# Two gated cross-attention layers with feed-forward blocks on one core: waits of the prologue rebuilt, silu left in PSUM, a norm on ScalarE, a value bias as a product, no shared gate

## The chip, the cores and the metric
One core of a Trainium2 chip runs the whole program. The metric is the device time of one execution in microseconds. Instructions go in order on five engines: TensorE (PE), VectorE (DVE), ScalarE (ACT), GpSimd (POOL) and SyncE (SP), which here only issues transfers. A wait is a semaphore count; an instruction behind a waiting one on its engine waits too.

## The reference
`x` has 1024 rows of 128, the context 6404 rows of 128. Four steps add to `x`:

```python
x = x + tanh(g_xattn[0]) * attention0(layernorm(x), ctx)           # q, k, v with biases bq, bk, bv; softmax
x = x + tanh(g_ffn[0])   * gated_cell(layernorm(x))                # 3 gates, tanh of the output
x = x + tanh(g_xattn[1]) * attention1(x, ctx, mask)                # layernorms of x, of ctx and of the result:
                                                                   #   q = ln_t(x) Wq + bq, k = ln_a(ctx) Wk + bk, v = ln_a(ctx) Wv + bv
                                                                   #   ln_p(softmax(mask(q k / sqrt 128)) v)
x = x + tanh(g_ffn[1])   * experts(x)                              # 32 routed experts (6 per row), 16 anchors (1 per row),
                                                                   #   one shared: silu(x g) * (x u) d; the shared one has weight 1
```

## The kernel before, in words
The 1024 rows are two halves of 512 queries (4 tiles of 128). The context is 51 tiles of 128 keys, in 13 groups of 4. The product of context and key weights is moved to the query side: keys are the context itself, scaled by 256 (`SPLIT`), and each float32 factor is split into two float16 parts, high and low, multiplied as high·high + high·low + low·high.

**Prologue (to about 60 us).** ScalarE scales context chunks into `v_f` (`full`, L517). POOL forms the difference of neighbouring groups (`diff`, L401). ScalarE casts it to the high part (`diff` on ScalarE, L524 and L527), POOL subtracts for the low part (`diff_low`, L412), and SP issues the transposing transfers of both parts into `c_key` (`turn_keys`, L290): group by group, high parts 5 groups ahead of low ones. Low-part buffers rotate by 3 and wait for the landing of 3 groups before. Meanwhile half 0's rows are normalised (`norm_a`, the root on POOL at L378, `norm_b` at L788), transposed on TensorE, multiplied with the joint weight `m0` and cast to `q_hi` (`query0`, L549 to L553). The joint weight and two bias columns come from one group of products, L1276 to L1278, behind five loads. `first_max` (L1266, L839) then multiplies query tiles with 13 groups of keys and takes maxima over them on VectorE; dummy products (`busy`, L1237) keep TensorE at work. Half 1's normalisation needs `nmr`, minus mean times root, which VectorE makes behind group 5 (L859) and ScalarE uses (L583). `shift(0, 0)` turns the maxima into `scr` (L979 to L988), and `first_shift` (L1317) adds it to the scores. TensorE's queue between `first_max` of group 12 and the shift: two `first_scores`, the bias columns of half 1 (L1252, L1253), one `any` product (L1552), 6 dummies. POOL's queue behind the low parts: `low_v` 0 and 1 (L394), a wait for the shift, `low_v` 2 and 3, the roots of `column(0)` (L386, L388).

**Attention, four phases** (layer 0 on half 0 and 1, layer 1 on half 0 and 1; 51 tiles each, 61 to 412 us). For each tile TensorE makes scores (L1336 to L1338), ScalarE exponentials twice, `p_hi` and `p_f` (L667, L668), VectorE or POOL `p_lo` (L883, L453), TensorE twelve value products (L1370 to L1372). The work between layers is interleaved by tables of tile numbers. Layer 1's tail is `post(h, i)`: transposed averages (0), ScalarE's copy with the gain of `ln_a` (1, L638), the value product (3, L1490), the value bias added (L1070), norm 6 or 8 (4, 5), gain and addition (6, 7), norm 7 or 9 (8, 10), transpose and split (12, 13), router logits and routing (13 to 20), coefficients transposed and copied to `cw_sb` (22, 21; L654). The value bias is first raised by `ln_a_b` times the value weights (L1058, L1486, L1062). For half 0 it runs inside the last phase (`POST_DVE`, `POST_PE`, `POST_ACT`), for half 1 inside the experts' loop (`MOE_PE`, `MOE_ACT`, `MOE_DVE`: chunk number to parts, behind that chunk's own work).

**Experts, 42 chunks** of 128 hidden columns (per half: 16 of routed experts, 4 of anchors, 1 of the shared one). TensorE makes gate and up products three chunks ahead (`gate_up`, L1519 to L1521) into three pairs of PSUM banks. ScalarE takes silu from the gate bank to `hid` (L722); VectorE multiplies `hid` with the coefficients (`t1`, L1176) and with the up product (`t2`, L1184); ScalarE casts the high part (L730), POOL subtracts for the low part (L489), TensorE adds the down products (L1531 to L1533). The coefficients go from `cw_sb` to memory and come back spread over partitions (SP, L338 to L352), in the groups of `CW_GROUPS`; the last group is the shared expert's row of ones. At the end of a half VectorE adds the result (L1190) and SP stores it.

The lines that carry the order around the change:

```python
        WARM = (11, 4, 6)
        MOE_PE = {3: 12, 4: 13, 11: 22}
        MOE_ACT = {4: 10, 5: 12, 6: 14, 12: 21}
        MOE_DVE = {1: (3, 4), 2: (5, 6, 7, 8), 3: (10,), 6: (15,), 7: (16,), 8: (17,), 9: (18,), 10: (19,), 11: (20,), 12: (13,)}
        CHUNKS = [(0, 8), (8, 24), (24, 40), (40, 50)]
```

## Time and profile before

| | us |
|---|---|
| three runs | 521.05, 515.33, 520.96 |
| median | 520.96 |
| the profiled execution, whole | 522.83 |
| its span, first to last instruction | 520.7 |

Busy in the span: TensorE 477.0 us (92%), VectorE 402.0 (77%), ScalarE 361.9 (70%), POOL 212.6 (41%). The mean granted TensorE clock is 0.980. A profile row names the source line, the engine, the operation, output and input tiles, how often it ran, and how long; "idle before" is time in which the engine stood still ahead of it, with what ended the wait. Matmuls overlap, so a TensorE row's duration can exceed its distance to the next. An engine's busy share says little where stages differ, so the rows below are taken stage by stage.

### The profile page before, as it was taken

How to read it: one execution, taken by the hardware profiler on the slowest of the kernel's cores; microseconds unless marked ns; L12 is line 12 of the kernel's file. 1: busy time of each engine (PE TensorE's matmuls, PEld its weight loads, DVE VectorE, ACT ScalarE, POOL GpSimd, SP SyncE). 2: the span in 40 equal slices, each digit the busy share in tenths (PEclk: the TensorE clock that was granted, in tenths of full speed). 3: DMA queues.
4: the chain of work that ended last, by engine and by line, in shares of the span. 5: the costliest groups of instructions: out<-in, count | busy, mean ns of one | idle time of the engine just before them, and what ended most of it. 6: DMA issues, size and time to landing. Idle time of an engine off the chain costs nothing.

```text
span 520.7 us, 11112 instructions
## 1 busy us (share of the span) xinstructions
PE 477.0 (92%) x4353; PEld 306.0 (59%) x4358; DVE 402.0 (77%) x875; ACT 361.9 (70%) x657; POOL 212.6 (41%) x203
## 2 busy tenths in 40 slices
PE   6949999999989999999999999899899879679996
PEld 3414566566666765566676556567577645346664
DVE  5799599988676759966897998688755586997764
ACT  2635589999877765568999557778799735265553
POOL 3895389899611135500102552011000044256554
PEclk8888999999999999999999999999999997999999
DMA  8664222233247000003000000000099000049700
GB/s 271 142 99 93 50 22 42 41 53 52 42 103 142 1 1 0 1 2 83 23 1 1 3 1 2 1 1 1 13 207 217 3 1 1 2 95 203 158 2 21
DMA packets 48453, 28.61 MB, mean 55 GB/s; under 512 B 35757, under 2 KB 41361, under 8 KB 48145
## 3 DMA queue, kind: packets, MB, share of 16 engines
q1 hardware_dynamic: 46336, 24.03, 23.0%
q10 hardware_dynamic: 2064, 3.88, 2.2%
q8 instruction: 34, 0.56, 0.5%
q14 instruction: 19, 0.15, 0.1%
HBM read 20.43 MB, written 0.79 MB: 41 GB/s over the span
## 4 chain that ended last, share of the span: by engine, by line
PE 64%; DVE 24%; ACT 6%; issue 3%; POOL 1%; DMA 1%; SPq 0%; POOLq 0%; ACTq 0%; DVEq 0%
PE acc L1370 6%; PE acc L1371 6%; PE acc L1372 6%; PE bk L1301 6%; PE sco L1336 6%; PE sco L1338 6%; PE sco L1337 6%; DVE p_lo L883 4%; DVE mx L887 3%; DVE mx L839 2%; ACT p_hi L667 2%; PE sco L1266 2%; PE sco L1520 2%; PE sco L1521 2%; PE sco L1519 2%
## 5 line engine op out<-in xcount | busy, mean ns | idle before, releaser
L883 DVE TENSOR_TENSOR p_lo<-p_f,p_hi 128x512 f16<-128x512 f32 x141 | 100.1, 723 | 43.3 <-ACT p_f L668 42.8
L887 DVE TENSOR_REDUCE mx<-bk 128x1 f32<-128x512 f32 (+1 forms) x156 | 97.0, 661 | 14.0 <-PE bk L1301 13.7
L453 POOL TENSOR_TENSOR p_lo<-p_f,p_hi 128x512 f16<-128x512 f32 x63 | 75.9, 1210 | 52.2 <-ACT p_f L668 52.2
L489 POOL TENSOR_TENSOR p_lo<-p_f,p_hi 128x512 f16<-128x512 f32 x42 | 48.9, 1165 | 107.3 <-ACT p_hi L730 107.3
L667 ACT ACTIVATE p_hi<-sco,ck 128x512 f16<-128x512 f32 (+1 forms) x102 | 70.5, 691 | 26.0 <-PE sco L1338 23.6
L667 ACT ACTIVATE p_hi<-sco 128x512 f16<-128x512 f32 (+1 forms) x102 | 60.9, 597 | 37.8 <-PE sco L1338 32.0
L1370 PE MATMUL acc<-h_val,p_hi 128*128 128x128 f16 (+1 forms) x408 | 73.6, 219 | 7.6 <-DVE p_lo L883 5.1
L1370 PE MATMUL acc<-c_val,p_hi 128*128 128x129 f16 (+1 forms) x408 | 74.6, 220 | 3.4 <-DVE p_lo L883 1.8
L1371 PE MATMUL acc<-c_val,p_hi 128*128 128x128 f16 (+1 forms) x408 | 74.5, 220 | 0.0
L1372 PE MATMUL acc<-c_val,p_lo 128*128 128x129 f16 (+1 forms) x408 | 74.4, 219 | 0.0
L1372 PE MATMUL acc<-h_val,p_lo 128*128 128x128 f16 (+1 forms) x408 | 73.5, 219 | 0.0
L1371 PE MATMUL acc<-h_val,p_hi 128*128 128x128 f16 (+1 forms) x408 | 73.5, 219 | 0.0
L668 ACT ACTIVATE p_f<-sco,ck 128x512 f32<-128x512 f32 (+1 forms) x102 | 70.2, 688 | 0.0
L668 ACT ACTIVATE p_f<-sco 128x512 f32<-128x512 f32 (+1 forms) x102 | 60.7, 595 | 0.0
L1370 PEld LDWEIGHTS acc<-h_val,p_hi 128*128 128x128 f16 (+1 forms) x408 | 39.8, 98 | 22.2 <-DVE p_lo L883 9.9
L378 POOL TENSOR_TENSOR lnrs<-lnve,mhalf 128x4 f32<-128x4 f32 x10 | 12.9, 1285 | 97.9 <-DVE lnve L783 61.4
L1370 PEld LDWEIGHTS acc<-c_val,p_hi 128*128 128x128 f16 (+1 forms) x408 | 39.5, 97 | 18.2 <-DVE p_lo L883 6.1
L1371 PEld LDWEIGHTS acc<-h_val,p_hi 128*128 128x128 f16 (+1 forms) x408 | 39.9, 98 | 9.8
L1371 PEld LDWEIGHTS acc<-c_val,p_hi 128*128 128x128 f16 (+1 forms) x408 | 39.6, 97 | 10.1 <-issue 0.3
L730 ACT CAST p_hi<-p_f 128x512 f16<-128x512 f32 x42 | 25.7, 613 | 22.7 <-DVE p_f L1184 22.7
L1372 PEld LDWEIGHTS acc<-c_val,p_lo 128*128 128x128 f16 (+1 forms) x408 | 40.0, 98 | 0.0
L1372 PEld LDWEIGHTS acc<-h_val,p_lo 128*128 128x128 f16 (+1 forms) x408 | 39.9, 98 | 0.0
(297 smaller groups left out, 1195.6 us busy)
## 6 DMA issues: line engine op xcount, KB each, us to landing
ctx_nat<-in_ctx_dram ACTq DMA_DIRECT2D x2, 1024.0 KB, 7.9
ctx_nat<-cw_rows SPq DMA_DIRECT2D x2, 1024.0 KB, 13.6
h_val<-cw_rows SPq DMA_DIRECT2D x2, 1024.0 KB, 15.2
ctx_nat<-cw_rows SPq DMA_DIRECT2D x2, 512.0 KB, 5.9
c_val<-cw_rows SPq DMA_DIRECT2D x2, 512.0 KB, 18.8
h_val<-cw_rows SPq DMA_DIRECT2D x2, 512.0 KB, 6.2
h_key<-cw_rows SPq DMA_DIRECT2D x2, 512.0 KB, 20.1
c_val<-cw_rows SPq DMA_DIRECT2D x4, 192.0 KB, 18.5
```

What stands on the lines that cost most here:

```text
L453: nc.gpsimd.tensor_tensor(p_lo[:, c % GRP, :], p_f[:, c % GRP, :], p_hi[:, c % GRP, :], ALU.subtract).then_inc(sem("p_low_pool"), 1)
L489: nc.gpsimd.tensor_tensor(p_lo[:, s, :], p_f[:, s, :], p_hi[:, s, :], ALU.subtract).then_inc(sem("hid_lo"), 1)
L667: nc.scalar.activation(p_hi[0:n, s, :], sco[0:n, s, :], ACT.Exp, scale=ATT_SCALE / PROD, bias=away)
L668: nc.scalar.activation(p_f[0:n, s, :], sco[0:n, s, :], ACT.Exp, scale=ATT_SCALE / PROD, bias=away).then_inc(sem("exps"), 1)
L883: V.tensor_tensor(p_lo[0:n, s, :], p_f[0:n, s, :], p_hi[0:n, s, :], ALU.subtract).then_inc(sem("p_low"), 1)
L887: V.reduce_max(mx[:, j, g:g + 1], bank[:, 0:n], axis=AX.X).then_inc(sem("mx"), 1)
L1301: T.matmul(bank[:, 0:n], qs[:, (ph + 1) % 2, j * D:(j + 1) * D], keys[:, 0, g * GRP:min(NT, g * GRP + GRP), :].rearrange("p t d -> p (t d) ...
L1336: T.matmul(sco[:, s, :], kk[:, 0, t, :], q_hi[:, h, :], start=bool(L) or c < GRP, stop=False, skip_group_check=True)
L1337: T.matmul(sco[:, s, :], kk[:, 0, t, :], q_lo[:, h, :], start=False, stop=False, skip_group_check=True)
L1370: T.matmul(out, hi, v_hi, start=t == 0 and q % 2 == 0, stop=False, skip_group_check=True)
L1371: T.matmul(out[:, 0:D], hi, v_lo, start=False, stop=False, skip_group_check=True)
L1372: last = T.matmul(out, lo, v_hi, start=False, stop=t == FULL, skip_group_check=True)
```

## The change
- **Prologue.** The bias columns are no longer in the first product group: they come behind `query0(0, 0)`, into another bank, with their own scaling on ScalarE. The second context chunk (16 tiles) is loaded as two of 8, in front of the second half of `x`; ScalarE scales chunk 1 ahead of the query. VectorE takes the statistics of context tiles 0 to 3 between `norm_a(0)` and `norm_b(0)`, and POOL begins its differences only when the normalised rows are done. `nmr` of half 1 is made by POOL in two instructions behind the root. TensorE's `weights` and `query0(1, ·)` come one group earlier; half 1's bias columns and the `any` product move from behind `first_max` to group 11; dummies go from (11, 4, 6) to (12, 6) and 4. All four first `low_v` wait for the shift. Two of the high parts move up on ScalarE. The product of two bias columns becomes a `tensor_scalar`.
- **Layer 1's tail.** `ln_a_b` is added in ScalarE's copy; the value bias is added by a product of ones with bias / 128 into the same PSUM group; norm 6 and 8 read PSUM. Norm 8 is applied by ScalarE (`nmr8`). For half 1 the parts move one to five chunks later.
- **Experts.** Silu is written back to its gate bank, and the coefficients are multiplied from there into `hid`; TensorE's gate product waits for that multiplication. For the shared expert silu goes to `hid` and no coefficient is loaded or multiplied.

The diff, cut to the changed lines and their neighbours, with twelve columns of indentation taken off where there are as many:

```diff
@@ -139,6 +139,7 @@
         nmr = sb("nmr", [128, QT])
+        nmr8 = sb("nmr8", [128, QT])
         neg1 = sb("neg1", [128, 1])
@@ -180,7 +181,7 @@
         return ap[:, t0 - lo:t0 - lo + n, :]
-        CW_GROUPS = [(0, 4, ME), (4, 8, ME), (12, 4, ME), (16, 3, MA), (19, 1, MA), (20, 1, D)]
+        CW_GROUPS = [(0, 4, ME), (4, 8, ME), (12, 4, ME), (16, 3, MA), (19, 1, MA)]
         cq = sb("cq", [128, HALVES, QT])
@@ -199,16 +200,16 @@
         AHEAD = 5
-        WARM = (11, 4, 6)
+        WARM = (12, 6)
         LOW_V = {4: 5, 6: 6, 11: 7, 15: 8, 22: 9, 26: 10, 29: 11, 31: 12}
...
         SPLIT0 = 4
-        MOE_PE = {3: 12, 4: 13, 11: 22}
-        MOE_ACT = {4: 10, 5: 12, 6: 14, 12: 21}
-        MOE_DVE = {1: (3, 4), 2: (5, 6, 7, 8), 3: (10,), 6: (15,), 7: (16,), 8: (17,), 9: (18,), 10: (19,), 11: (20,), 12: (13,)}
+        MOE_PE = {4: 12, 5: 13, 13: 22}
+        MOE_ACT = {3: 5, 5: 10, 6: 12, 7: 14, 15: 21}
+        MOE_DVE = {1: (4,), 2: (5,), 3: (6, 7, 8), 4: (10,), 7: (15,), 8: (16,), 9: (17,), 10: (18,), 11: (19,), 12: (20,), 17: (13,)}
         MOE_C = HALVES * MOE_T
@@ -239,7 +240,7 @@
 return 0, []
-        CHUNKS = [(0, 8), (8, 24), (24, 40), (40, 50)]
+        CHUNKS = [(0, 8), (8, 16), (16, 24), (24, 40), (40, 50)]
         COLUMNS = [(0, 8), (8, 20), (20, 36), (36, NT)]
@@ -345,10 +346,8 @@
                 rows = cw_dram[h, 0:NE, :].rearrange("(t e) q -> e t q", e=2)[e, t0:t0 + n, :]
-            elif w == MA:
+            else:
                 rows = cw_dram[h, NE:NE + NA, :].rearrange("(t e) q -> e t q", e=4)[e, t0 - 16:t0 - 16 + n, :]
-            else:
-                rows = cw_dram[h, NE + NA:NE + NA + 1, :]
             sp.dma_start(cw_tiles(h, t0, n)[e * w:(e + 1) * w], rows.unsqueeze(0).broadcast_to([w, n, QH])).then_inc(
@@ -412,17 +411,24 @@
                             d_hi[g][:, 0:n * D].rearrange("p (t d) -> p t d", t=n), ALU.subtract).then_inc(sem("d_lo"), 1)
+pool.wait_ge(sem("n0"), 1)
 for g in range(1, NG + 1):
...
         inv_root(1)
+        pool.wait_ge(sem("ln_inv"), 2)
+        nc.gpsimd.tensor_tensor(nmr[:, :], lnmv[:, 1, :, 0], lnrs[:, 1, :], ALU.mult).then_inc(sem("nmr_abs"), 1)
+        pool.wait_ge(sem("nmr_abs"), 1)
+        nc.gpsimd.tensor_scalar(nmr[:, :], nmr[:, :], -1.0, None, ALU.mult).then_inc(sem("nmr"), 1)
     if g >= AHEAD:
...
 for g in range(4):
-    if g == 2:
+    if g == 0:
         pool.wait_ge(sem("dg"), 1)
@@ -490,7 +496,7 @@
         inv_root(8)
-    if c == 3:
+    if c == 4:
         inv_root(9)
@@ -549,22 +555,25 @@
         act.wait_ge(sem("q0"), h + 1)
-        act.wait_ge(sem("m0"), 1)
+        act.wait_ge(sem("m0"), 2)
         nc.scalar.activation(q_hi[:, h, :], b7[:, :], ACT.Identity, bias=m0[:, D:D + 1]).then_inc(sem("q_hi"), 1)
+load(1)
 act.dma_start(xres[:, 1], xv[1]).then_inc(sem("in_x1"), 16)
-load(1)
+load(2)
 act.wait_ge(sem("in_c0"), 16)
...
 full(0)
-load(2)
+load(3)
 act.wait_ge(sem("m0_ps"), 1)
-nc.scalar.mul(m0[:, :], b7[:, 0:D + 2], SPLIT).then_inc(sem("m0"), 1)
+nc.scalar.mul(m0[:, 0:D], b7[:, 0:D], SPLIT).then_inc(sem("m0"), 1)
+full(1)
+query0(0, 0)
+act.wait_ge(sem("m0_ps"), 2)
+nc.scalar.mul(m0[:, D:D + 2], acc[:, 1, 0:2], SPLIT).then_inc(sem("m0"), 1)
 diff(1)
-query0(0, 0)
-full(1)
-load(3)
 query0(0, 1)
+load(4)
 for c in range(1, 7):
@@ -583,14 +592,14 @@
         last.then_inc(sem("n0"), 1)
-for c in range(3):
-    high(c)
+    if c in (3, 4):
+        high(c - 3)
 weights(0)
...
 query0(1, 0)
-high(3)
+high(2)
 query0(1, 1)
-for c in range(4, 7):
+for c in range(3, 7):
     high(c)
@@ -635,7 +644,14 @@
         act.wait_ge(sem("oT"), h + 3)
-        nc.scalar.mul(opT[:, :], b6[:, :], C["L1_xattn_ln_a_g"]).then_inc(sem("oT_sb"), 1)
+        nc.scalar.activation(opT[:, :], b6[:, :], ACT.Identity, scale=C["L1_xattn_ln_a_g"],
+                             bias=C["L1_xattn_ln_a_b"]).then_inc(sem("oT_sb"), 1)
+    elif i == 5:
+        act.wait_ge(sem("nmr8"), 1)
+        for q in range(QT):
+            last = nc.scalar.activation(nrm[:, q, :], b6[:, q * D:(q + 1) * D], ACT.Identity, scale=lnrs[:, 8, q:q + 1],
+                                        bias=nmr8[:, q:q + 1])
+        last.then_inc(sem("a_nrm"), 1)
     elif i == 10:
@@ -717,9 +733,12 @@
     act.wait_ge(sem("gate_m"), c + 1)
-    if c >= 3:
+    to = gate_bank(c)
+    if c % MOE_T == MOE_T - 1:
         act.wait_ge(sem("t2"), c - 2)
-    nc.scalar.activation(hid[:, c % 3, :], gate_bank(c), ACT.Silu, scale=1.0 / PROD).then_inc(sem("silu"), 1)
+        to = hid[:, c % 3, :]
+    nc.scalar.activation(to, gate_bank(c), ACT.Silu, scale=1.0 / PROD).then_inc(sem("silu"), 1)
 def high(c):
@@ -840,23 +859,21 @@
 norm_a(0, xres[:, 0])
+dve.wait_ge(sem("in_c0"), 16)
+stats(range(0, 4))
 norm_b(0, xres[:, 0], nrm, "n0")
-dve.wait_ge(sem("in_c0"), 16)
-stats(range(0, 8))
+stats(range(4, 8))
+marks(0)
 dve.wait_ge(sem("in_x1"), 16)
 norm_a(1, xres[:, 1])
-marks(0)
 dve.wait_ge(sem("in_bq"), 16)
 dve.wait_ge(sem("in_bk"), 16)
-V.scalar_tensor_tensor(bqbk[:, :], C["L0_xattn_bq"], SPLIT, C["L0_xattn_bk"], ALU.mult, ALU.mult).then_inc(sem("bqbk"), 1)
+V.tensor_scalar(bqbk[:, :], C["L0_xattn_bq"], C["L0_xattn_bk"], SPLIT, ALU.mult, ALU.mult).then_inc(sem("bqbk"), 1)
 query0(0, 0)
...
         query0(0, 1)
-    elif g == 5:
-        dve.wait_ge(sem("ln_inv"), 2)
-        V.scalar_tensor_tensor(nmr[:, :], lnmv[:, 1, :, 0], -1.0, lnrs[:, 1, :], ALU.mult, ALU.mult).then_inc(sem("nmr"), 1)
 def consts(part):
@@ -917,7 +934,7 @@
     last.then_inc(sem("o_nrm"), 1)
-POST_DVE = {1: (0,), 2: (2,), 3: (1, 3, 4), 5: (5, 6), 6: (7, 8), 8: (10,), 11: (13,), 13: (15,), 14: (16,),
+POST_DVE = {1: (0,), 2: (2,), 3: (4,), 5: (5, 6), 6: (7, 8), 8: (10,), 11: (13,), 13: (15,), 14: (16,),
             15: (17,), 16: (18,), 17: (19,), 18: (20,)}
@@ -1055,24 +1072,25 @@
     if i == 0 and h == 0:
-        V.tensor_scalar(avg[:, 0, :], ones[:, :], C["L1_xattn_ln_a_b"], None, ALU.mult).then_inc(sem("shift_rows"), 1)
+        V.tensor_scalar(R["L1_xattn_bv"], R["L1_xattn_bv"], 1.0 / D, None, ALU.mult).then_inc(sem("bv_part"), 1)
         link(V.tensor_scalar(R["L1_xattn_ln_p_b"], R["L1_xattn_ln_p_b"], tg[:, 1:2], None, ALU.mult))
-    elif i == 1:
-        dve.wait_ge(sem("bias_ps"), 1)
-        link(V.tensor_tensor(R["L1_xattn_bv"], R["L1_xattn_bv"], b7[:, 0:D], ALU.add))
     elif i == 2:
...
         link(last)
-    elif i == 3:
+    elif i == 4:
         dve.wait_ge(sem("o1_ps"), h + 1)
-        link(V.tensor_tensor(scr[:, :, :], rows_of(b6), over(R["L1_xattn_bv"]), ALU.add))
-    elif i == 4:
-        norm_a(6 + 2 * h, scr)
+        norm_a(6 + 2 * h, rows_of(b6))
+    elif i == 5 and h == 0:
+        norm_b(6 + 2 * h, rows_of(b6), nrm)
     elif i == 5:
-        norm_b(6 + 2 * h, scr, nrm)
+        dve.wait_ge(sem("ln_inv"), 9)
+        V.scalar_tensor_tensor(nmr8[:, :], lnmv[:, 8, :, 0], -1.0, lnrs[:, 8, :], ALU.mult, ALU.mult).then_inc(sem("nmr8"), 1)
     elif i == 6:
+        if h:
+            dve.wait_ge(sem("a_nrm"), 1)
         link(V.scalar_tensor_tensor(nrm[:, :, :], nrm[:, :, :], tg[:, 1:2], over(R["L1_xattn_ln_p_g"]), ALU.mult, ALU.mult))
@@ -1173,11 +1191,15 @@
             dve.wait_ge(sem(f"cw_in{h}_{k}"), 16 * (D // w))
-    V.tensor_tensor(hid[:, c % 3, :], hid[:, c % 3, :], cw_tiles(h, t, 1)[:, 0, :], ALU.mult).then_inc(sem("t1"), 1)
+    if t == MOE_T - 1:
+        return
+    if c >= 3:
+        dve.wait_ge(sem("t2"), c - 2)
+    V.tensor_tensor(hid[:, c % 3, :], gate_bank(c), cw_tiles(h, t, 1)[:, 0, :], ALU.mult).then_inc(sem("t1"), 1)
 def t2(c):
-    dve.wait_ge(sem("t1"), c + 1)
+    dve.wait_ge(sem("t1"), c + 1 - (c + 1) // MOE_T)
     dve.wait_ge(sem("up"), c + 1)
@@ -1242,12 +1264,13 @@
         pe.wait_ge(sem("t0_sb"), h + 1)
-        pe.wait_ge(sem("m0"), 1)
+        pe.wait_ge(sem("m0"), 1 + h)
         T.matmul(b7[:, :], m0[:, 0:D], opT[:, :], start=True, stop=True).then_inc(sem("q0"), 1)
...
             pe.wait_ge(sem("bqbk"), 1)
+            pe.wait_ge(sem("m0"), 2)
         for q in range(QT):
@@ -1271,26 +1294,34 @@
 busy(WARM[0], acc[:, 0, :])
-for s in ("in_q", "in_k0", "in_bq", "in_bk", "in_id"):
+for s in ("in_q", "in_k0", "in_id"):
     pe.wait_ge(sem(s), 16)
-T.matmul(b7[:, 0:D], wraw[:, 0, :], wk0[:, :], start=True, stop=True)
-T.matmul(b7[:, D:D + 1], wk0[:, :], C["L0_xattn_bq"], start=True, stop=True)
-T.matmul(b7[:, D + 1:D + 2], wraw[:, 0, :], C["L0_xattn_bk"], start=True, stop=True).then_inc(sem("m0_ps"), 1)
+T.matmul(b7[:, 0:D], wraw[:, 0, :], wk0[:, :], start=True, stop=True).then_inc(sem("m0_ps"), 1)
 busy(WARM[1], acc[:, 0, :])
 query0(0, 0)
-busy(2, acc[:, 0, :])
+pe.wait_ge(sem("in_bq"), 16)
+pe.wait_ge(sem("in_bk"), 16)
+T.matmul(acc[:, 1, 0:1], wk0[:, :], C["L0_xattn_bq"], start=True, stop=True)
+T.matmul(acc[:, 1, 1:2], wraw[:, 0, :], C["L0_xattn_bk"], start=True, stop=True).then_inc(sem("m0_ps"), 1)
+busy(1, acc[:, 0, :])
 query0(0, 1)
...
 for g in range(NG + 1):
-    first_max(g, acc[:, 0, :] if g < 9 else b7[:, :] if g < 12 else b6[:, :])
+    if g == 11:
+        pe.wait_ge(sem("w_out"), 2)
+    first_max(g, b7[:, :] if 7 < g < 11 else acc[:, 0, :])
     if g == 1:
         query0(0, 2)
-    elif g in (8, 9):
-        weights(g - 8)
-    elif g in (10, 11):
+    elif g in (7, 8):
+        weights(g - 7)
+    elif g in (9, 10):
         pe.wait_ge(sem("q_lo"), 1)
-        query0(1, g - 10)
+        query0(1, g - 9)
+    elif g == 11:
+        query0(1, 2)
+        pe.wait_ge(sem("any"), 1)
+        T.matmul(b6[:, 4:5], ones[:, :], small[:, 8:9], start=True, stop=True).then_inc(sem("any_ps"), 1)
 def max_mm(ph, c, g, j):
@@ -1398,7 +1429,7 @@
         T.matmul(b7[:, D + 1:D + 2], cent[:, :], Z1, start=True, stop=True).then_inc(sem("m1_ps"), 1)
-POST_PE = {0: 0, 1: 1, 2: 3, 9: 12, 11: 13, 20: 22}
+POST_PE = {0: 0, 2: 3, 9: 12, 11: 13, 20: 22}
 def main(ph):
@@ -1481,13 +1512,13 @@
         transp4(b6, scr, "oT")
-    elif i == 1 and h == 0:
-        pe.wait_ge(sem("shift_rows"), 1)
-        T.matmul(b7[:, 0:D], avg[:, 0, :], wv1[:, :], start=True, stop=True).then_inc(sem("bias_ps"), 1)
     elif i == 3:
         pe.wait_ge(sem("oT_sb"), 3 + h)
+        pe.wait_ge(sem("bv_part"), 1)
         for q in range(QT):
-            last = T.matmul(b6[:, q * D:(q + 1) * D], opT[:, q * D:(q + 1) * D], wv1[:, :], start=True, stop=True)
+            o = b6[:, q * D:(q + 1) * D]
+            T.matmul(o, ones[:, :], R["L1_xattn_bv"], start=True, stop=False)
+            last = T.matmul(o, opT[:, q * D:(q + 1) * D], wv1[:, :], start=False, stop=True)
         last.then_inc(sem("o1_ps"), 1)
@@ -1511,8 +1542,10 @@
         pe.wait_ge(sem("x3_lo"), h + 1)
-    if c >= 3:
+    if c >= 3 and (c - 3) % MOE_T == MOE_T - 1:
         pe.wait_ge(sem("silu"), c - 2)
+    elif c >= 3:
+        pe.wait_ge(sem("t1"), c - 2 - (c - 2) // MOE_T)
     for w, out, done in ((moe_g, gate_bank(c), "gate_m"), (moe_u, up_bank(c), "up")):
@@ -1547,11 +1580,7 @@
 first_scores(1)
-query0(1, 2)
-pe.wait_ge(sem("any"), 1)
-T.matmul(b6[:, 4:5], ones[:, :], small[:, 8:9], start=True, stop=True).then_inc(sem("any_ps"), 1)
-pe.wait_ge(sem("w_out"), 2)
-busy(WARM[2], acc[:, 0, :])
+busy(4, acc[:, 0, :])
 pe.wait_ge(sem("dg"), 1)
```

## Rows read from the trace of the kernel before

**Rows 1.** Timeline of VectorE, prologue: start us, duration us, line, operation, idle before.
```profile
7.75 2.05 DVE L788 TENSOR_SCALAR nrm<-xres,lnmv,lnrs 128x128 f32<-128x128 f32 x4 [1.20 <-POOL lnrs L378]
17.21 4.61 DVE L839 TENSOR_REDUCE mx<-sco 128x2 f32<-128x1024 f32 x4
22.82 2.36 DVE L839 TENSOR_REDUCE mx<-sco 128x2 f32<-128x1024 f32 x2 [1.00 <-PE sco L1266]
31.95 6.27 DVE L859 SCALAR_TENSOR_TENSOR nmr<-lnmv,lnrs 128x4 f32<-128x4 f32 x1
54.87 0.87 DVE L988 TENSOR_SCALAR scr<-ident,small 128x128 f32<-128x128 f32 x4
60.40 0.69 DVE L883 TENSOR_TENSOR p_lo<-p_f,p_hi 128x512 f16<-128x512 f32 x1 [4.65 <-ACT p_f L668]
```

**Rows 2.** Timeline of POOL, 31 to 39 us.
```profile
31.44 1.27 POOL L401 TENSOR_TENSOR h_key<-h_val 128x512 f32<-128x512 f32 x1
...
37.06 1.15 POOL L412 TENSOR_TENSOR p_lo<-h_key,p_f 128x512 f16<-128x512 f32 x1
```

**Rows 3.** Timeline of SP, the last seven transposes.
```profile
41.58 9.05 SPq L290 DMA_TRANSPOSE c_key<-p_lo  x7
```

**Rows 4.** Line L290, the 26 transposes: time from issue to landing.
```profile
DMA to landing us min/median/max: 2.3/2.5/7.8
```

**Rows 5.** Timeline of ScalarE, prologue.
```profile
17.35 1.13 ACT L527 CAST p_f<-h_key 128x512 f16<-128x512 f32 x2
59.18 0.60 ACT L667 ACTIVATE p_hi<-sco 128x512 f16<-128x512 f32 x1 [3.68 <-PE sco L1317]
```

**Rows 6.** Timeline of TensorE, prologue.
```profile
9.05 0.77 PE L1276 MATMUL bk<-wk,hid 128*128 128x128 f32 x2 [3.11 <-DMA cols<-in_L_xattn_bk_dram]
58.04 1.02 PE L1317 MATMUL sco<-scr,ones 128*128 128x512 f32 x2
```

**Rows 7.** Busy time by stretch: length, five engines, granted clock, DMA share, GB/s.
```profile
39.50:44.00 4.50, 4.49 (x14) 1.68 (x15) 3.90 (x4) 3.66 (x6) 1.79 (x2) 0.62 0.44 89
430.00:440.00 10.00, 9.50 (x66) 6.28 (x66) 5.60 (x16) 5.77 (x13) 4.16 (x4) 0.73 0.00 1
470.00:480.00 10.00, 10.00 (x97) 6.46 (x95) 7.08 (x11) 5.69 (x11) 5.80 (x5) 1.00 1.05 202
```

**Rows 8.** Timelines of VectorE and POOL, first attention phase, one meeting.
```profile
97.56 1.60 DVE L883 TENSOR_TENSOR p_lo<-p_f,p_hi 128x512 f16<-128x512 f32 x1
97.46 1.16 POOL L448 TENSOR_TENSOR h_val<-ctx_nat,h_val 128x512 f16<-128x512 f32 x1
```

**Rows 9.** Timeline of VectorE, experts, half 1's tail and routing.
```profile
418.62 0.69 DVE L1070 TENSOR_TENSOR scr<-bk,rows 128x512 f32<-128x512 f32 x1 [1.00 <-PE bk L1490]
422.33 2.05 DVE L788 TENSOR_SCALAR nrm<-scr,lnmv,lnrs 128x128 f32<-128x128 f32 x4 [0.17 <-POOL lnrs L378]
428.91 0.16 DVE L1085 SCALAR_TENSOR_TENSOR nmr<-lnmv,lnrs 128x4 f32<-128x4 f32 x1 [0.17 <-POOL lnrs L378]
438.65 1.59 DVE L1176 TENSOR_TENSOR hid<-hid,ctx_nat 128x512 f32<-128x512 f32 x1
```

**Rows 10.** Timeline of ScalarE, experts.
```profile
429.29 1.64 ACT L642 ACTIVATE nrm<-xres,nmr,lnrs 128x128 f32<-128x128 f32 x4
459.09 0.58 ACT L654 COPY cw_sb<-bk 64x512 f32<-64x512 f32 x1 [2.83 <-PE bk L1220]
510.64 0.60 ACT L722 ACTIVATE hid<-sco 128x512 f32<-128x512 f32 x1 [0.86 <-PE sco L1521]
512.61 0.60 ACT L722 ACTIVATE hid<-acc 128x512 f32<-128x512 f32 x1 [0.86 <-PE acc L1521]
```

**Rows 11.** Timeline of TensorE, half 1's value product.
```profile
417.53 1.05 PE L1490 MATMUL bk<-wv,opT 128*128 128x128 f32 x8
```

**Rows 12.** DMA issues of the last 58 us: size each, median us to landing.
```profile
h_val<-cw_rows SPq DMA_DIRECT2D x2, 1024.0 KB, 15.2
```

**Rows 13.** Timeline of POOL, the last chunk.
```profile
515.38 1.15 POOL L489 TENSOR_TENSOR p_lo<-p_f,p_hi 128x512 f16<-128x512 f32 x1 [0.44 <-ACT p_hi L730]
```

## The prediction, made before the changed kernel ran

> **What bounds the kernel now.** I read the granted clocks and busy times by stretch first, then the chain of waits, then each engine's timeline in the two places that the diff touches: the 60 us before the attention loop, and the experts' loop. The attention loop between them is bound by TensorE, ScalarE and VectorE in turn, and the diff leaves it nearly alone.
>
> The prologue is a race of two chains. VectorE takes 26 first maxima of some 1.15 us from 17.21 on and then builds the shift, ready at 54.87 + 0.87 = 55.74 [rows 1]. SP issues 26 key transposes; nearly all follow one another without a gap, and the last seven end at 41.58 + 9.05 = 50.63 [rows 3]. In VectorE's chain stands a 4-element instruction, `nmr`, that took 6.27 us, from 31.95 to 38.22 [rows 1]; its like in the experts took 0.16 [rows 9]. POOL is busy all that time, with six large instructions end to end, the first at 31.44, the last ending at 38.21 [rows 2]: `nmr` ends as POOL falls idle. TensorE starves behind it, and its clock is granted at 0.62 from 39.5 to 44 [rows 7]. At the other end TensorE holds the ready shift up: it runs bias columns and dummy products until 58.04 [rows 6], 2.3 us after 55.74. The first `p_lo` comes at 60.40 [rows 1].
>
> In the experts TensorE is full from 470 on [rows 7], and chunks follow at 1.97 us, the interval of the last two silus, 510.64 to 512.61 [rows 10]. Before some 460 VectorE bounds: it carries half 1's attention tail and the routing, from 418.62 [rows 9] to the coefficients that ScalarE copies at 459.09 [rows 10], and TensorE falls to a granted 0.73 between 430 and 440 [rows 7].
>
> **The change, part by part.**
> *`nmr` moves to POOL.* VectorE loses 6.27 us and keeps nothing; POOL gets two 4-element instructions and two waits for itself behind the root. SP paces the pair of POOL's large instructions (1.27 + 1.16 [rows 2], against 2 x 9.05 / 7 = 2.6 of SP [rows 3]), so some of that hides. I take 6.2.
>
> *The end of the prologue.* The bias columns and the `any` product move ahead of group 12, the dummies fall from 6 to 4: the 2.3 us go. Columns within the loop cost what they cost at group 1, where VectorE idled 1.00 us [rows 1]. Net 1.3.
>
> *The start.* TensorE waited until 9.05 for the last small column load, 3.11 us of idleness [rows 6]; now the large product waits for the weights alone and the columns come later. VectorE's normalisation met POOL and took 2.05 us for four instructions, where four like ones at 54.87 took 0.87 [rows 1]; POOL now starts behind it. The second context load is cut to 8 tiles, and its scaling moves ahead of the query. Against this: POOL's first difference comes some 1 us later (behind the normalisation); the statistics of 4 tiles go ahead of it, hidden in its 1.20 us wait for the root [rows 1]; and one transpose took 7.8 us to land [rows 4]. I read it as the first, issued at about 6 us under the context loads, so the first keys land near 13.7 in any case, and maxima begin near 14.4 instead of 17.21: 2.8 us. ScalarE's cast pair that sets off the unbroken run of transposes, at 17.35 [rows 5], stands behind the query and one scaling and should come between 12.6 and 14.6. I take 2.8 for both chains; ends 0 and 4.7.
>
> *POOL's low values.* All four now wait for the shift, where two did. At 1.15 us each [rows 2] and with the root behind them they keep POOL busy for some 6.5 us after the shift; the first `p_lo`, with both inputs in SBUF, is due 2.4 us after it. If it waits for one POOL instruction, as one did at 97.56 (1.60 instead of 0.69, beside POOL's of 97.46 [rows 8]), at most 1.15; I take 0.6. Ends: nothing, and 4.1 to the end of the train.
>
> *Sum of the prologue.* VectorE's chain: 60.4 - 6.2 - 1.3 - 2.8 = 50.1 for the first `p_lo`. It must also follow the last landing: last issue near 49.4, 2.5 us later [rows 4] is 51.9, minus 2.8 is 49.1. VectorE's chain is the later one by 1.0; with the 0.6 it is 50.7, a gain of 9.7. What is late next are the transposes. ScalarE's other work (norm, weights, high halves) moves within a queue that idled 3.68 us before the first exponential [rows 5]; it costs nothing while that lasts.
>
> *Half 0's tail, in the last attention phase.* The bias as a product adds as many passes as stand there, eight for 1.05 us [rows 11]; VectorE saves an addition, 0.69 in its like at 418.62 [rows 9], and a small one, TensorE the old bias product. Product, statistics, root: +1.0 - 0.7. The attention loop has other limits beside it: 0, ends -0.5 and +1.
>
> *Half 1's tail.* The same +0.3. The normalisation goes from VectorE, 2.05 us with POOL in it [rows 9], to ScalarE, where four such took 1.64 [rows 10]. The chain does not shorten, but VectorE does one chunk's two products in its shadow, so one chunk more is done when the routing ends, worth 1.97 us in the full stretch. Less the 0.3: 1.6.
>
> *Silu stays in PSUM.* VectorE's gate then has one input in SBUF. The blocked one at 438.65 took 1.59 instead of 0.69 [rows 9], one more lost about 0.3: 1.2 us. Gates blocked later lie under TensorE. The price in PSUM: no ScalarE instruction of this trace writes there; VectorE's addition at 418.62 reads PSUM in 0.69, like a gate from SBUF. I take nothing; the slower end is a rival below. TensorE's gate product now waits for VectorE's gate, not for silu; the bank is asked for three chunks, 5.9 us, later, and in the routing stretch the up product waited for the later instruction already: nothing.
>
> *No shared product.* Chunks 20 and 41 lose 0.69 us on VectorE and a 256 KB transfer. Only the last counts: the final cast comes 0.7 earlier, but POOL, idle 0.44 before the last chunk [rows 13], can use 0.4 of it.
>
> *The routing, one chunk later.* ScalarE's copy of the coefficients goes from chunk 12 to 15. I put it 2.7 us later than 459.09 [rows 10], while chunks run 2.7 earlier. The second group, 15.2 us to landing [rows 12], then lands near 480.8, and chunk 25 can take it until about 481. It just holds; a miss costs up to 2 us.
>
> Experts together: 1.6 + 1.2 + 0.4 = 3.2; with a full clock between 430 and 440 some 2 more, with late coefficients 2 less.
>
> Total 9.7 + 3.2 = 12.9. The profiled execution took 522.83 (span 520.7): 509.9. The median shown, 520.96, is 1.9 below it: 508.
>
> **A rule against this sum.** The row shows a wait of 6.27 us, past five starts of POOL instructions. The Trainium skill, page "SBUF — State Buffer", section "SBUF: two separate sides", lets the engine that starts first keep the shared port pair for its whole instruction, the other being blocked until then; by that `nmr` would wait 0.8 us, the rest of the instruction of 31.44. The trace disagrees in this row, and agrees at 97.56. What the rule makes of the time is the third rival.
>
> **The rivals.**
> 1. *No earlier start.* The second context load or the first keys land late and both chains begin where they did. For it: that landing of 7.8 us. Gain 12.9 - 2.8 = 10.1: 510.9.
> 2. *POOL's train starves the first `p_lo`*, as it starved `nmr`, until the port is idle. Against it: the row of 97.56. It costs 4.1 instead of 0.6: 511.6.
> 3. *The 6.27 us are an accident of some executions.* The usual wait is the rest of one POOL instruction, and removing it is worth 0.8. For it: one of the three runs, 515.33, lies 5.6 below the others. Against: two of three don't. Gain 12.9 - 5.4: 513.5.
> 4. *The experts' gain is eaten*: coefficients late, or POOL's lock meets the routing's other two-input instructions instead of the gates: 511.2.
> 5. *Slower.* ScalarE's silu into PSUM is slow, 42 times. It takes 0.60 now, with 0.86 idle before it in each chunk [rows 10]. Beyond 1.46 it bounds the 29 chunks of the full stretch; at 1.46 + 12.9 / 29 = 1.9 all gain is gone, at 2.3 the time is 508 + 24 = 532. Nothing in the trace excludes it; the nearest row, a PSUM read, shows no surcharge. The Trainium skill, page "ScalarE: Activation LUTs", section "Step-by-step: what each stage is for", calls PSUM ScalarE's lower-latency destination; no row here shows it.
>
> **How the numbers follow.** Forecast 0.52 (504 to 511 by its bounds), no earlier start 0.12, starved `p_lo` 0.14, accident 0.11, experts eaten 0.08, slower 0.03. The range 503 to 514.5 takes in the first five but for their outer edges. A measurement of this kernel tells about 2%, 10.4 us, from no change: the border is at 510.5. Faster by more: four fifths of the forecast's own 0.52, and a third of the 0.45 of cases that lie 0.4 to 3 us beyond the border: 0.57. Within 2%: 0.40. Slower: 0.03.
>
> **What would show it.** Right: no hole in the first maxima, a full clock at 40 us, the shift's product within 0.1 us of the shift, the first `p_lo` near 50.7, the transposes' end near 47.8, no gate over 0.75 us, silu at 0.6, TensorE full from about 458. Wrong: maxima that wait for keys all along, a first `p_lo` of several us, TensorE waiting at chunk 21 or 25, or a new idle stretch with a fallen clock anywhere before 60 us.

## The result: 515.88 us, a gain of 0.7 %, and the profile after

The changed kernel took 515.88 us in the median of 20 runs (513.01 to 521.37); the kernel before, run beside it, took 521.00 (515.29 to 524.78). The ratio is 0.9928, with a 95 % interval of 0.9902 to 0.9955: a gain clear of the noise, 5.1 us by the medians and 2.3 to 5.1 by the interval, and within the 2 % that count as no change. The ratios, here and below, are estimated from the runs within 1.5 % of their kernel's fastest and so need not be the quotient of the medians. The forecast was 508.0, range 503 to 514.5.

The profiled execution after took 513.01 us (span 511.1), the fastest of the 20. The one before took 522.83, above its median. So the two traces lie 9.8 apart where the medians lie 5.1 apart: nearly half of what this pair shows is not what the change is worth.

In the prologue the pair moved nearly as forecast. VectorE's timeline after (start us, duration us, engine, line, operation, idle before):

```profile
7.76 1.12 DVE L807 TENSOR_SCALAR nrm<-xres,lnmv,lnrs 128x128 f32<-128x128 f32 x4
11.24 0.26 DVE L839 TENSOR_SCALAR ck<-mask_i 128x51 f32<-128x51 int32 x1 [1.17 <-DMA mask_i<-in_mask_BxS_ik_dram]
15.40 4.67 DVE L858 TENSOR_REDUCE mx<-sco 128x2 f32<-128x1024 f32 x4 [1.48 <-PE sco L1289]
47.50 0.87 DVE L1005 TENSOR_SCALAR scr<-ident,small 128x128 f32<-128x128 f32 x4
50.89 3.07 DVE L900 TENSOR_TENSOR p_lo<-p_f,p_hi 128x512 f16<-128x512 f32 x2 [2.51 <-ACT p_f L684]
```

The normalisation met nobody (1.12 for 2.05 in [rows 1]). `nmr` is gone from this engine, the shift is ready at 48.37, and the first `p_lo` starts at 50.89, against 60.40 before and 50.7 forecast. TensorE takes the shift at once, and the last seven transposes end at 46.92 (50.63 in [rows 3]); TensorE's and SP's timelines:

```profile
48.43 1.12 PE L1348 MATMUL sco<-scr,ones 128*128 128x512 f32 x2
37.73 9.19 SPq L291 DMA_TRANSPOSE c_key<-p_lo  x7
```

But the two `p_lo` take 3.07 together instead of 1.38. GpSimd's timeline shows what stands beside them, the four low values in one train:

```profile
48.46 4.96 POOL L393 TENSOR_TENSOR c_val<-h_val,c_val 128x512 f16<-128x512 f32 x4 [3.25 <-DVE scr L1005]
```

**Where the 9.5 us went.** The second exponential of every tile (one line of the kernel) starts at the same distance from its neighbours in both traces almost everywhere, so one view gives the gain along the kernel. That line before, then after (duration min/median/max ns, first and last start us):

```profile
L668 ACT ACTIVATE p_f<-sco x102: 570/592/629, 59.7 to 237.3; 128x512 f32<-128x512 f32 x100, 4x512 f32<-4x512 f32 x2
L668 ACT ACTIVATE p_f<-sco,ck x102: 662/681/774, 238.7 to 409.5; 128x512 f32<-128x512 f32 x100, 4x512 f32<-4x512 f32 x2
```

```profile
L684 ACT ACTIVATE p_f<-sco x102: 569/592/629, 50.2 to 229.7; 128x512 f32<-128x512 f32 x100, 4x512 f32<-4x512 f32 x2
L684 ACT ACTIVATE p_f<-sco,ck x102: 662/680/776, 231.1 to 403.6; 128x512 f32<-128x512 f32 x100, 4x512 f32<-4x512 f32 x2
```

The first starts 9.5 earlier, the last of layer 0 7.6, the last of all 5.9, and the end 9.6. Tile by tile, 1.05 is lost between tiles 3 and 4 (the interval is 2.89 instead of 1.84), 0.82 between tiles 6 and 7 (2.98 instead of 2.16), then under 0.1 over some 150 tiles, then 1.7 net in the last phase. There the two stretches by the same measure, after and then before (length, busy time of five engines, granted clock):

```profile
330.00:334.00 4.00, 3.52 (x23) 2.71 (x24) 3.16 (x8) 0.88 (x3) 0.00 (x0) 0.57 0.00 0
```

```profile
338.00:342.00 4.00, 3.95 (x47) 3.25 (x48) 3.41 (x8) 2.31 (x4) 0.00 (x0) 1.00 0.00 0
```

In both traces TensorE had been idle for 1.70 us ahead of this, behind the averages; the granted clock fell to its lower level, 1.2 GHz, in one and not in the other.

**The experts.** With silu in PSUM every gate of the 40 takes 0.67 to 0.69; before, six took 0.92 to 1.59 (one of them in [rows 9]), 2.2 us in all. Silu itself (min/median/max ns) is no slower into PSUM than into SBUF, 582 against 594 within this kernel:

```profile
L741 ACT ACTIVATE sco<-sco x28: 577/582/609, 405.7 to 501.5; 128x512 f32<-128x512 f32 x28
L741 ACT ACTIVATE hid<-acc x2: 591/594/598, 460.4 to 503.5; 128x512 f32<-128x512 f32 x2
```

The lowered clock of 430 to 440 [rows 7] is gone:

```profile
430.00:440.00 10.00, 8.54 (x74) 4.87 (x72) 9.46 (x40) 4.21 (x8) 3.87 (x4) 1.00 0.01 2
```

At chunks 24 to 26 the silus are 11.2 us earlier than before, 5.3 of it won since the attention's end. Then VectorE and ScalarE show this:

```profile
470.00 0.74 DVE L1212 SCALAR_TENSOR_TENSOR xres<-bk,small,xres 128x512 f32<-128x512 f32 x1
475.01 0.69 DVE L1198 TENSOR_TENSOR hid<-sco,h_val 128x512 f32<-128x512 f32 x1 [4.27 <-issue]
```

```profile
453.61 0.58 ACT L670 COPY cw_sb<-bk 64x512 f32<-64x512 f32 x1 [1.28 <-PE bk L1242]
476.46 0.62 ACT L749 CAST p_hi<-p_f 128x512 f16<-128x512 f32 x1 [3.93 <-DVE p_f L1206]
```

The gate of 475.01 is chunk 25's, the first that needs the second group of coefficients. It stands idle for 4.27 us, and afterwards the gain is 9.1: 2.1 lost.

### The profile page after: what moved, and what is told of

Read it like the earlier page. It is cut to its first block, busy times and chain, and to the rows that moved or that the text cites. A ratio compares the mean times of both kernels' runs of the same rounds, so it can differ in the third digit from the quotient of the medians.

```text
span 511.1 us, 11132 instructions
## 1 busy us (share of the span) xinstructions
PE 474.2 (93%) x4372; PEld 305.2 (60%) x4372; DVE 390.6 (76%) x866; ACT 363.1 (71%) x662; POOL 213.2 (42%) x205
## 4 chain that ended last, share of the span: by engine, by line
PE 62%; DVE 23%; ACT 6%; issue 3%; DMA 3%; POOL 1%; SPq 0%; POOLq 0%; ACTq 0%; DVEq 0%
PE acc L1401 7%; PE acc L1402 6%; PE acc L1403 6%; PE bk L1332 6%; PE sco L1367 6%; PE sco L1368 6%; PE sco L1369 6%; DVE p_lo L900 5%; DVE mx L904 3%; DVE mx L858 2%; ACT p_hi L683 2%; ACT p_f L684 2%; DMA cols<-in_L_xattn_bk_dram 2%; PE sco L1289 1%; PE bk L1564 1%
## 5 line engine op out<-in xcount | busy, mean ns | idle before, releaser
L900 DVE TENSOR_TENSOR p_lo<-p_f,p_hi 128x512 f16<-128x512 f32 x141 | 102.7, 742 | 42.0 <-ACT p_f L684 41.6
L904 DVE TENSOR_REDUCE mx<-bk 128x1 f32<-128x512 f32 (+1 forms) x156 | 97.0, 661 | 14.0 <-PE bk L1332 13.7
L1401 PEld LDWEIGHTS acc<-c_val,p_hi 128*128 128x128 f16 (+1 forms) x408 | 39.5, 97 | 19.1 <-DVE p_lo L900 7.2
## 6 DMA issues: line engine op xcount, KB each, us to landing
h_key<-cw_rows SPq DMA_DIRECT2D x2, 512.0 KB, 19.1
```

Source lines behind the costliest of these rows:

```text
L900: V.tensor_tensor(p_lo[0:n, s, :], p_f[0:n, s, :], p_hi[0:n, s, :], ALU.subtract).then_inc(sem("p_low"), 1)
L904: V.reduce_max(mx[:, j, g:g + 1], bank[:, 0:n], axis=AX.X).then_inc(sem("mx"), 1)
L1401: T.matmul(out, hi, v_hi, start=t == 0 and q % 2 == 0, stop=False, skip_group_check=True)
```

## The experiments

What follows rests on this table of profiled executions, read from the timelines. *First* and *third* are the starts of the first and third first maximum, *p_f* that of the first second exponential; *3-4* and *6-7* the intervals between tiles; *silus* the time from ScalarE's table load ahead of the first silu to the last silu but one; *pause* the interval between the silus of chunks 26 and 27 (the expectations count the table load as the first silu, and so call them 27 and 28). All in us.

| kernel | nmr | first | third | p_f | 3-4 | 6-7 | silus | pause |
|---|---|---|---|---|---|---|---|---|
| before | 6.27 | 17.2 | 19.5 | 59.7 | 1.84 | 2.16 | 100.4 | 2.0 |
| e1, before again | 6.50 | 15.3 | 17.5 | 59.2 | 1.85 | 2.15 | 100.3 | 2.0 |
| e2, nmr on GpSimd | - | 17.2 | 19.5 | 53.7 | 1.84 | 2.97 | 100.3 | 2.0 |
| e5, prologue alone | - | 16.3 | 19.3 | 51.8 | 2.90 | 2.98 | 100.7 | 2.0 |
| e14, the same again | - | 14.8 | 19.1 | 51.5 | 2.90 | 2.97 | 100.7 | 2.0 |
| e10, e2 with probes | - | 18.0 | 20.3 | 56.7 | 1.84 | 2.96 | 100.7 | 2.0 |
| e13, tails alone | 6.85 | 15.4 | 17.7 | 58.9 | 1.85 | 2.16 | 99.0 | 4.9 |
| e11, experts alone | 0.77 | 18.6 | 20.9 | 55.0 | 1.85 | 2.16 | 96.6 | 2.0 |
| e6, tails and experts | 0.77 | 17.4 | 19.6 | 53.8 | 1.84 | 2.15 | 97.4 | 5.2 |
| after | - | 15.4 | 17.7 | 50.2 | 2.89 | 2.98 | 97.2 | 5.0 |
| e3, after again | - | 16.7 | 20.0 | 52.5 | 2.89 | 2.98 | 97.5 | 5.3 |
| e4, nmr on VectorE | 0.49 | 17.5 | 20.7 | 53.6 | 2.89 | 2.97 | 98.2 | 5.4 |
| e7, low values split | - | 15.6 | 18.0 | 51.2 | 1.84 | 2.96 | 98.1 | 5.4 |
| e8, coefficients split | - | 14.5 | 18.8 | 51.2 | 2.90 | 2.97 | 95.1 | 2.0 |
| e9, both mends | - | 17.7 | 21.7 | 54.6 | 1.84 | 2.97 | 95.8 | 2.0 |
| e12, mends and dummies | - | 16.1 | 18.7 | 51.1 | 1.84 | 2.97 | 95.2 | 2.0 |

**The kernel before, again.** No edit.

> The kernel before once more, for a second profiled execution and the clock of each run. Its runs lie in two groups, 515.3 to 518.5 and 520 to 524.8. Theory A, the stall of the 4-element nmr is 6.27 us in every execution and the groups come from half-clock stretches of TensorE (each 3.4 or 6.8 us long): nmr again takes 5.5 to 7 us here, and the runs of the low group have a mean granted clock nearer 1.0 than those of the high group. Theory B, the stall comes and goes: nmr takes under 1.2 us in some execution, and then the first p_lo comes near 55 instead of 60.4.

Median 521.68 of 12 runs. `nmr` took 6.50 again, so both profiles of this kernel have the stall. The rest of theory A fell: runs at 515.3 and at 521.3 have the same mean clock, 0.986 and 0.987, so the clock alone does not make the two groups. Over all runs of the kernel before in these comparisons, 117, 34 lie at or below 518.5 and 83 at or above 519.7; the groups' medians are 516.2 and 521.8, 5.7 apart.

**Only nmr moved.**

```
-  dve: scalar_tensor_tensor(nmr, lnmv, -1.0, lnrs, mult, mult)
+  pool: tensor_tensor(nmr, lnmv, lnrs, mult); tensor_scalar(nmr, nmr, -1.0, mult)
```

> The kernel before with the one instruction nmr moved to GpSimd (two small ones there), nothing else. Theory A (the stall is in every execution, and all of it is on the path): the hole in the first maxima is gone, the first p_lo comes at 54.2 instead of 60.4, the time is 521 - 6.2 = 514.8 in the median and the low group falls to 509. Theory B (it comes and goes): the median falls to 515, the low group stays at 515. Theory C (something else takes the place): the first p_lo is later than 55.5, waiting for keys or for TensorE, and the median is 517 to 521.

Median 517.08 of 12, all but one run (614, at a mean granted clock of 0.748) between 514.9 and 519.0; ratio 0.9962 (0.9924 to 1.0000). In this profile the first second exponential comes 5.9 earlier than in the first one, and the first `p_lo` at 54.45, which A and B both allow. But the low end did not move (514.78 to 514.89): the upper group went into the lower one. That is theory B, the stall comes and goes, though the median is 2 above the 515 that B gave.

**The kernel after, again.**

> The kernel after once more. The profiled execution was the fastest of twenty, 2.9 us under the median. Theory A: the median run loses its 2.9 us to one or two more half-clock stretches of TensorE (a 6.8 us stretch costs up to 3.4 us of products); then a profiled execution near 516 shows such a stretch, with a mean clock of 0.993, and no other new wait. Theory B: it loses them to a wait that the profiled one did not have, in the first maxima or at chunk 25 of the experts.

Median 515.53, ratio 0.9927 (0.9889 to 0.9966). This execution, at 515.64, is a median one, and its `p_f` is 2.3 later than in the first profile. TensorE's and VectorE's timelines of it, and a stretch of it as in [rows 7]:

```profile
15.61 1.01 PE L1289 MATMUL sco<-c_key,q_hi 128*128 128x512 f16 x2 [3.54 <-DMA c_key<-p_f]
19.35 0.60 PE L1289 MATMUL sco<-c_key,q_hi 128*128 128x512 f16 x2 [0.38 <-DMA c_key<-p_f]
```

```profile
16.66 1.23 DVE L858 TENSOR_REDUCE mx<-sco 128x2 f32<-128x1024 f32 x1 [2.93 <-PE sco L1289]
18.37 1.23 DVE L858 TENSOR_REDUCE mx<-sco 128x2 f32<-128x1024 f32 x1 [0.48 <-PE sco L1289]
```

```profile
15.00:19.00 4.00, 3.35 (x8) 1.02 (x8) 1.86 (x2) 2.99 (x5) 4.00 (x4) 0.57 0.91 190
```

The first group's keys land later, at 15.5 instead of 14.6, and TensorE, idle 3.54 us for them, then runs at a granted 0.57, so the second maximum follows in 1.7 us instead of 1.14. That is the stretch of theory A, but it costs nothing in the end: at 19.35 TensorE has caught up and waits again, for the keys of the second group. They landed at 19.30 here and at 17.02 in the first profile, and these 2.3 us are the whole delay of the third maximum and of `p_f`: theory B. The profile of e8, further down, has the same hole at full clock, and larger. TensorE's timeline of it:

```profile
18.13 0.60 PE L1289 MATMUL sco<-c_key,q_hi 128*128 128x512 f16 x2 [2.33 <-DMA c_key<-p_f]
```

In the kernel before TensorE's first key product waits for the query and not for keys, and the keys of the second group, issued at 11.3, land within 2.8 us; in the kernel after, issued at 11.4, they take 5.6 (TensorE's timeline before, then that one issue before and after, with the time to landing):

```profile
16.56 0.61 PE L1266 MATMUL sco<-c_key,q_hi 128*128 128x512 f16 x2 [0.35 <-ACT q_hi L553]
c_key<-p_f SPq DMA_TRANSPOSE x1, 2.8
c_key<-p_f SPq DMA_TRANSPOSE x1, 5.6
```

**nmr back on VectorE, all else as after.**

> The kernel after with nmr back on VectorE, behind the sixth first maximum, as before. Theory A (the stall is whole and on the path): nmr takes 5 to 7 us, the first p_lo comes near 56.5 instead of 50.9 and the median is 516 + 6 = 522. Theory B (it comes and goes, or the GpSimd placement does not matter): nmr takes under 1.2 us, the median stays within 1 us of 516.

Median 517.36, ratio 0.9982 (0.9942 to 1.0022), 1.8 slower than the kernel after beside it, with intervals that overlap. `nmr` took 0.49 in the profile, theory B, with a median 1.4 above 516; here it is issued 1.6 us before GpSimd's train ends, so it could lose no more than that, and this run is no test of the long stall.

**Only the prologue; only the tails and experts.** The hunks of the diff ahead of the attention loop, and the others.

> The kernel before with the edits ahead of the attention loop alone (start order, waits of the first product, nmr on GpSimd, columns within the loop of first maxima, low values behind the shift); tails and experts as before. Theory A (the parts add up): the first exponential comes between 50 and 53 instead of 59.2 to 59.7, the interval between the exponentials of tiles 3 and 4 is 2.89 instead of 1.84 and that of tiles 6 and 7 is 2.97 instead of 2.16, and the median is 521.5 - 5.7 = 515.8. Theory B (the prologue's gain is worth less in most executions because its maxima begin up to 2 us later than in the profiled one): 517 to 518, with the first maximum after 16.5. Rival: it does more alone, 513, since the experts' part meets it badly.

> The kernel before with the edits of the two attention tails and of the experts alone; the prologue as before, with nmr on VectorE. Theory A (the parts add up): silu 25 is some 5 us earlier against silu 0 than before, then chunk 28's silu comes 5 us after chunk 27's because the second group of coefficients lands late, 2.1 us are lost there, and the median is 521.5 - 3.2 = 518.3. Rival: without the prologue's shift the coefficients are in time, 516.2. Rival: the experts' part gives nothing in most executions, 521.

The prologue alone: 518.54 of 11, ratio 0.9959 (0.9915 to 1.0003). The intervals of 2.90 and 2.98 are its own and `p_f` comes at 51.8, as theory A has it, but the median is 2.7 above A's and 0.5 above B's. The first maximum comes at 16.3. The others alone: 518.41 in the median, in two groups, five runs from 511.4 to 516.7 and seven from 518.4 to 519.7. That is the 518.3 of theory A. Its ratio of 0.9891 (0.9844 to 0.9938) flatters it; the medians, 518.41 and 521.53, stand at 0.994. The pause of 5.2 is there without the new prologue, so the late coefficients come of the tails and experts. Its prologue is that of before, instruction for instruction, and `nmr` took 0.77 (VectorE's timeline):

```profile
32.12 0.77 DVE L868 SCALAR_TENSOR_TENSOR nmr<-lnmv,lnrs 128x4 f32<-128x4 f32 x1
32.80 3.47 DVE L848 TENSOR_REDUCE mx<-sco 128x2 f32<-128x1024 f32 x3
```

with GpSimd's train beside it just as unbroken:

```profile
31.59 1.27 POOL L400 TENSOR_TENSOR h_key<-h_val 128x512 f32<-128x512 f32 x1
32.81 1.16 POOL L411 TENSOR_TENSOR p_lo<-h_key,p_f 128x512 f16<-128x512 f32 x1
33.92 1.27 POOL L400 TENSOR_TENSOR h_key<-h_val 128x512 f32<-128x512 f32 x1
```

It was issued 0.53 us into a GpSimd instruction and ended with it. In [rows 1, 2] it was issued 0.51 into the same one and waited for five more. Same code, same place, 0.77 or 6.27: this shows what e1 and e2 left open. The later edits do not decide it, as e11 has 0.77 too and e13 6.85. And the profiled executions fall as the groups do: the three with the long stall took 520.45 to 523.78, these two 514.84 and 515.15, of which 3 to 4 are the gain of the experts' edits in them.

**The two mends.** GpSimd waits for the shift behind two low values instead of ahead of four; and the second group of coefficients comes in halves.

```
-  if g == 0: pool.wait_ge(sem("dg"), 1)
+  if g == 2: pool.wait_ge(sem("dg"), 1)

-  CW_GROUPS = [(0, 4, ME), (4, 8, ME), (12, 4, ME), ...
+  CW_GROUPS = [(0, 4, ME), (4, 4, ME), (8, 4, ME), (12, 4, ME), ...
```

> The kernel after, with GpSimd's wait for the shift put back behind the first two of its four low values. Theory A (the train of low values holds up the first p_lo): the first p_lo takes 0.7 instead of 1.5, the interval of the exponentials of tiles 3 and 4 falls from 2.89 to 1.84, and the median is 515.7 - 1.05 = 514.6. Rival: GpSimd's first two low values meet the two-input work that builds the shift, the shift comes up to 2 us later and nothing or less than nothing is left, 516 to 517.

> The kernel after, with the second group of coefficients (eight tiles, 2 x 1024 KB) split in two groups of four tiles, so that chunk 25 waits for half as much. Theory A (late coefficients stop the experts at chunk 25): the first half lands some 4 us earlier than 475.0, the pause between the silus of chunks 27 and 28 (5.0) falls to 2 to 2.6, and the median is 515.7 - 2.1 = 513.6. Rival: the pause is not the transfer but the result of half 0 or the bank; it stays at 5 and the median at 515.7. Rival: SP issues two transfers more, 1.3 us, and a later group comes late; 514.5 to 516.

The first: 514.21 of 6, ratio 0.9870 (0.9830 to 0.9910). VectorE's timeline with a step of the shift and the two first `p_lo`, and GpSimd's with the low values:

```profile
47.14 0.95 DVE L1001 SCALAR_TENSOR_TENSOR small<-small,cq 128x4 f32<-128x4 f32 x1
51.91 0.69 DVE L900 TENSOR_TENSOR p_lo<-p_f,p_hi 128x512 f16<-128x512 f32 x1 [2.51 <-ACT p_f L684]
53.24 0.69 DVE L900 TENSOR_TENSOR p_lo<-p_f,p_hi 128x512 f16<-128x512 f32 x1 [0.64 <-ACT p_f L684]
```

```profile
45.80 2.27 POOL L393 TENSOR_TENSOR c_val<-h_val,c_val 128x512 f16<-128x512 f32 x2
49.48 2.28 POOL L393 TENSOR_TENSOR c_val<-h_val,c_val 128x512 f16<-128x512 f32 x2 [1.40 <-DVE scr L1005]
```

Two run ahead of the shift, the other two end at 51.76, before the first `p_lo`, and the interval of 2.89 is 1.84 again. The 2.96 of tiles 6 and 7 stays. The rival showed itself as well, in this one profile: the step of the shift at 47.14 met the second low value and took 0.95 instead of 0.16, and the shift came 0.8 later against the last maximum; in e9 and e12, with the same edit, it did not. The second: 513.35 of 5, ratio 0.9835 (0.9792 to 0.9877). The pause is gone and chunk 25's gate waits for nothing:

```profile
469.63 0.74 DVE L1212 SCALAR_TENSOR_TENSOR xres<-bk,small,xres 128x512 f32<-128x512 f32 x1
470.29 0.68 DVE L1198 TENSOR_TENSOR hid<-sco,h_val 128x512 f32<-128x512 f32 x1
```

So the 4.27 were the transfer, and it is worth the 2.1 expected. The pause fell to the regular 1.97.

**Both mends, and with dummies.** Last: `busy(2)` ahead of the first key products becomes `busy(12)`.

> The kernel after with both mends of the last experiments together: the shift's wait behind the first two low values, and the second group of coefficients in two halves. Theory A (they add up, 1.2 and 2.1): 515.7 - 3.3 = 512.4 in the median, with 508 to 509 in the best executions. Rival: one of them takes up what the other sets free, 513.5 to 514.

> As the kernel with both mends, and ten more dummy products on TensorE (2.1 us) ahead of the first key products, where it is idle for 2.6 to 3.5 us. Theory A (the half-clock stretch at 15 us, seen in half of the profiled executions of the new prologue, costs 1 us and comes of that idleness): no such stretch, the first two intervals of first maxima at 1.14, and the median 0.3 to 1.0 below that of both mends. Rival: the dummies delay the first key products and it is 0 to 1 slower.

Both mends: 512.11 of 6, ratio 0.9853 (0.9807 to 0.9900). They add up, 512.4 having been expected. With dummies: 511.38 of 6, ratio 0.9855 (0.9799 to 0.9911); the stretch at 15 us stayed at full clock,

```profile
15.00:19.00 4.00, 2.81 (x12) 1.22 (x14) 2.70 (x3) 3.11 (x5) 4.00 (x4) 1.00 1.05 274
```

but it did so without dummies in the kernel after and in e7, e8 and e14 too, the second group's keys landed at 18.0 here and at 20.6 in e9, and six runs do not tell 0.7 us from nothing. Either version beats both kernels: the one before by 1.5 %, the one after, which did not run beside them, by some 0.7 %, by the medians.

**What makes the stall.**

> The kernel before with nmr on GpSimd, and behind the first maxima of each of ten groups two probes on VectorE of 128 x 4 elements, written to a tile that nobody reads: one with a single input in SBUF (tensor_scalar), then one with two (the form of nmr). Theory A (a two-input instruction waits until GpSimd's unbroken train ends): the first probe of two inputs takes 5 to 20 us, until GpSimd's first gap, the single-input ones stay at 0.15 to 0.3. Theory B (it waits for the rest of one GpSimd instruction): every two-input probe takes 0.15 to 1.3 us. Theory C (which of the two it is is decided anew each time VectorE asks, by how the next GpSimd instruction stands): both kinds are seen among the ten.

Of the ten pairs of probes, each behind a group's maxima, six fell into GpSimd's train and four behind it. Those that waited, and two of two inputs in the train that did not:

```profile
22.54 0.85 DVE L863 TENSOR_SCALAR probe<-lnrs 128x4 f32<-128x4 f32 x1
23.30 0.23 DVE L864 SCALAR_TENSOR_TENSOR probe<-lnmv,lnrs 128x4 f32<-128x4 f32 x1
28.44 1.25 DVE L864 SCALAR_TENSOR_TENSOR probe<-lnmv,lnrs 128x4 f32<-128x4 f32 x1
31.94 0.15 DVE L864 SCALAR_TENSOR_TENSOR probe<-lnmv,lnrs 128x4 f32<-128x4 f32 x1
34.35 1.12 DVE L864 SCALAR_TENSOR_TENSOR probe<-lnmv,lnrs 128x4 f32<-128x4 f32 x1
```

None took over 1.25: theory B for this execution. The two-input probes of 28.44 and 34.35 started 0.05 us into a GpSimd instruction and waited until it ended; the four that did not wait started within 0.02 us of a hand-over from one GpSimd instruction to the next. The long stall did not show itself, and one single-input probe waited 0.85. What decides between one instruction and the whole train I did not find.

**The experts' edits alone; the tails' alone.**

> The kernel before with the edits of the experts alone (silu into PSUM, its waits, no product for the shared expert); the routing's schedule and both tails as before. To be read against the 100.4 us between the first and the last silu before, and 98.1 with coefficients late by 2.1 in the kernel with tails and experts. Forecast's terms: gates 1.2 and the last product 0.4, so 99.2 between the silus and coefficients in time (no pause behind chunk 27). Rival: without the moved schedule nothing is gained, 100.4; rival: it is all of the gain, 96 to 98.

> The kernel before with the edits of the two attention tails and the moved schedule of the routing alone: value bias by full products, statistics on PSUM, half 1's normalisation on ScalarE; silu, gates and the shared product as before. Read against 100.4 us from the first to the last silu before, 96.6 with the experts' edits alone and 97.4 with both. The forecast's term: one chunk more done during the routing, 1.6 gained, 98.8. Rival: the later coefficients stop chunk 25 here too, a pause of 4 to 5 us behind chunk 27 and 2.1 lost, 100.9. Rival: with silu still in SBUF the gates are blocked as before and the schedule gives nothing: 100.4, coefficients in time.

The experts' edits: 96.6, 3.8 gained and coefficients in time, where 1.2 had been expected between the silus: the second rival. How much of it is gates and how much the clock, which no longer falls at 423 to 435 us, these runs do not part. The tails' edits: 99.0 with the pause of 4.9, so 1.4 gained, net of the 2.1 of the pause; that this lies by the expected 98.8 is luck, as no pause was in that. On top of the experts' edits they lose 0.8 (97.4 for 96.6), and with the coefficients split they gain 0.8 to 1.5 (95.8, 95.2 and 95.1 in e9, e12 and e8).

**The prologue alone, again.**

> The kernel with the prologue's edits alone once more. Four of its eleven runs lay at 522.7 to 523.9, the other seven at 515.7 to 520.4, although nmr is on GpSimd. Theory A (a wait of some executions elsewhere in the new prologue or the old tails): again a quarter or more of the runs above 522, and the profile, if it falls there, shows a VectorE instruction of two inputs that takes over 2 us. Theory B (chance): no run above 522, median 516.5 to 518.

Median 518.84 of 12, none over 521.4; ratio 0.9993 (0.9952 to 1.0035). The four runs at 523 did not come back, and no wait stood out in the profile: B, though the median is 1 above its range. Over both, 23 runs, the median is 518.8, no better than the 517.1 of `nmr` moved alone. Against the kernel before beside it the prologue gained 3.0 and 1.5 by the medians, `nmr` alone 4.4.

## Why the prediction was wrong

The direction was right, the size was not: 12.9 forecast, 5.1 measured. Term by term:

- **nmr, 6.2.** The mechanism, a wait for GpSimd's train, was right where it occurs, and the term over-sized, as one execution was taken for the kernel. Where it stalls, `p_f` comes at 59.2 to 59.7 and 58.9, mean 59.3; where it does not or is moved (e2, e6, e11), mean 54.2. So 5.1 in some 83 of 117 runs, and nothing in the others: 3.6 (e2, which moves `nmr` alone, gained 3.9 in the mean of its runs without the one at 614, and 4.4 in the median). The third rival named this, priced it for all executions instead of a share, and gave it 0.11. Its evidence, the one run of three at 515.33, was in the numbers shown. This miss is 2.6.
- **The start, 2.8.** This step failed outright. The old prologue's third maximum comes at 17.5 to 20.9 in six profiles, mean 19.1, the new one's at 17.7 to 21.7 in nine, mean 19.3. The forecast put the maxima 0.7 behind the first keys' landing near 13.7 and let the others follow without a hole. The first keys landed at 13.8 to 16.5, and the first maximum is 0.8 earlier in the mean. The hole is the second group's keys: issued at 11.2 to 11.9, they land at 17.0 to 20.6 in eight of the nine, and the third maximum starts 0.7 later in seven of these and 1.1 in e9; in the old order they landed at 14.1 to 15.6, before TensorE asked. Only in e5, where they landed at 15.6, does the lowered clock at 15 us hold the third maximum up. Which of the moved loads delays these keys no run separates. The 17.21 that the 2.8 were counted from was also one draw: in the old order TensorE waits for the query, and the first maximum comes at 15.3 to 18.6. The first rival was right, with its worth of 2.8.
- **The end of the prologue, 1.3.** Right and under-sized. Against e2, from the last maximum to `p_f` it is 4.25 for 7.1, and the columns in the loop cost 1.1 (28.2 from third to last maximum, for 27.1): 1.8 net.
- **The low values, 0.6.** The train holds up two `p_lo`, 0.8 and 0.95, and tile 4 comes 1.05 later (e7). Within its bounds and under-sized by 0.5; the second rival's 4.1 never came.
- **Not foreseen: 0.82 at tiles 6 and 7.** In every kernel with `nmr` on GpSimd or the new prologue, e2 included, in none of the others. GpSimd's and VectorE's two-input work meets there in another order: in the trace after, a low value of 1.61 and a `p_lo` of 1.67 together, ahead of GpSimd's `p_lo`.
- **Half 0's tail, 0.** Held: over tiles 3 to 11 of the last phase e4 and e9, at full clock, take 14.9 us for 14.8 before. The 1.7 lost there in the pair of traces are, but for 0.1, chance: the lowered clock between 330 and 341 is in five of sixteen profiles, two of them with the old tails (e1, e2), and a like one between 143 and 153 in five others.
- **Experts, 3.2.** The sum was right, 2.2 to 3.2 between the silus (mean 2.7) and 0.5 at the end, by terms that were not. Half 1's tail is worth 0.8 to 1.5 of its 1.6, and only where the coefficients are in time (e9, e12 and e8 against e11). The step "it just holds" failed: the coefficients miss chunk 25, 2.1 lost, as the fourth rival said. What hid this is the clock between 430 and 440, which I had left out of the sum as 2 more: it stays at full speed all through the routing in the ten profiles with the tails' or the experts' edits, and falls for 7 to 8 us between 423 and 437 in all six without. The row of landing, 15.2 [rows 12], starts only behind the write of the coefficients and its landing. From ScalarE's copy to the last byte it took 21.4 (453.61 to 475.01), where I reckoned 19.0.
- **Silu into PSUM, nothing; gates, 1.2.** Right in sign, as [rows 9, 10] let one guess: silu is 0.015 faster, and of the gates 2.2 were blocked, not 1.2.
- **The baseline.** The sum was made against a profiled execution at 522.83 and shifted by 1.9, the distance to the median. That one is in the upper group; the change folds the two groups into one. A shift by a constant cannot say that.

Added up with these: 3.6 - 0.2 (third maximum) + 1.8 - 1.05 - 0.82 + 3.1 = 6.4, of which the runs show 5.1 by the medians and 4.5 by the means (e3: 5.9 and 5.6). Between 0.5 and 2 us stay unassigned. They seem to lie in the prologue: its terms add up to 3.3, where it gained 3.0 and 1.5 alone, while tails and experts gained the 3.1 of their terms (e6), all by the medians; why the prologue's edits gave less in the runs than in the traces stays open. The profiled executions of the old kernel lie 1 to 2 above their group's median and that of the new one 2.9 under its own, and the chance stretches of lowered clock are of this size.

**The two rules.** The row of `nmr` stood against the Trainium skill's rule of the SBUF port; the runs now show both, 0.77 by the rule and 6.27 to 6.85 against it, for one instruction in one place. The Trainium skill, page "SBUF — State Buffer", section "SBUF: two separate sides", has the blocked engine wait until the first one's instruction is done; e6, e11, e4 and the ten probes agree, three profiles do not. Weighing the rule against a single trace, I took the trace for the rule's refutation; it was one of two outcomes. The Trainium skill, page "ScalarE: Activation LUTs", section "Step-by-step: what each stage is for", calls PSUM ScalarE's lower-latency destination; the trace agrees, by 582 ns against 594.

## What to carry to other kernels

A tiny instruction with a huge time in one profile is a lottery ticket until a second profile shows it: look first whether the runs' times fall in groups as far apart as the stall is long, and count the stall by the share of runs in the upper group. Judge an earlier start by the first instruction that runs at the steady interval, not by the first one of its kind, and look when the data of the second and third land, too. And where a transfer "just holds" on a path that everything else is being pulled forward on, split it: halving the group cost nothing and gave back 2.1 us.

## What the runs showed of the hardware

- VectorE's two-input SBUF instruction beside an unbroken train of GpSimd's either waits for the rest of one instruction (0.77, 0.77) or for the whole train (6.27, 6.50, 6.85), at the same place in the program; 6.27 and the two of 0.77 were issued 0.51 to 0.53 into the same GpSimd instruction. By the groups of the run times about seven executions in ten have the long wait.
- The same idleness of TensorE is or is not followed by a lowered clock: it stands idle for 1.70 us early in the last phase in all sixteen profiles, and the clock fell to 1.2 GHz behind it in five. Such a stretch costs 1.5 to 1.7 us in the attention loop.
- The first transposed keys, issued at 5.7 to 6.3 us, landed between 13.7 and 16.5 in the sixteen profiles; the second ones, issued at 10.3 to 13.0, took 2.7 to 4.0 us with the old order of loads and 3.9 to 8.9 with the new one.
